# The last attention block rebuilt: heads in 32-row tiles, scores of two jobs together, maxima added by ones, division on queries, folded values

### What is the reference?

```python
query = hidden_states @ Wq
keyt = enc @ Wk
valt = enc @ Wv
hs = _mha(query, keyt, valt)                     # "main": 128 queries, 116 keys
ca_q1 = jnp.einsum('btc,th->bch', ca, Wq_ca)     # 96 rows
ca_q1 = ca_q1[:, indices, :]                     # repeated to 128 rows
ca_hs1 = _mha(ca_q1, residual, residual)         # "branch": 96 queries, 128 keys
ca_q2 = ca_hs1 @ Wq
ca_k2 = ca @ Wk_ca
ca_v2 = ca @ Wv_ca
ca_hs2 = _mha(ca_q2, ca_k2, ca_v2)               # 4 keys
out = hs + ca_hs2
out = out @ Wout + b_out
out = out + residual
```

### Which lines change?

All eight heads' scores of one kind (branch or main) go at once into two banks (X for the first scores, Y for the second). A head's queries and keys lie in 32 rows, so that four products of 32 rows, first scores of job i+1 and second scores of job i, stand on different row groups of TensorE. First scores have queries on the partitions and give only the maxima; second scores are computed again with keys on the partitions, and a product with ones adds the negated, transposed maximum before the exponential. Their numerators need no transpose. A column of ones in the values gives the sums; the weighted values are transposed, divided with queries on the partitions, and transposed back. The four-key values are multiplied by the output weights once, in the fold, so that a job's output is three products into one bank. GpSimd's block-diagonal keys and the copy of x fall away. The diff, cut to its core:

```diff
+    def tensor_outputs(pe):
+        pe.wait_ge(vT_ready, 2)
+        pe.wait_ge(k2_ready, 1)
+        for g in range(B // 4):
+            for s, (r0, r1, n) in enumerate(parts):
+                last = pe.matmul(BANK[:, D * g:D * g + D], vT[0:r1 - r0, s, 128 * g:128 * g + 128],
+                                 W.piece("wout_" + n, r1 - r0), start=(s == 0), stop=(s == 1))
+        last.then_inc(v2_done, 1)
+    def scalar_outputs(act):
+        act.wait_ge(v2_done, 1)
+        act.activation(v2[:, :, :], BANK[:, 0:2 * D].rearrange("p (g n) -> p g n", g=2), ACT.Copy).then_inc(v2_ready, 1)
...
+    X, Y = M.S1, M.S2
+    PV, TURN, MT, PRJ = M.ps[4:8]
+    xT_ps, sc_ps = MT[:, 256:512], TURN[0:C, 256:288]
     scale = DL ** -0.5
+    BRANCH, MAIN = 0, 1
+    queries, members = (C, N), (N, NE)
...
+        def exps(j, kind):
+            rows, cols = members[kind], queries[kind]
+            act.wait_ge(s2_done, 2 * j + kind + 1)
+            if j >= 1:
+                act.wait_ge(pv_done[kind], j)
+            act.activation(p[0:rows, kind, :].rearrange("p (n c) -> p n c", n=HL)[:, :, 0:cols],
+                           Y[0:rows, :].rearrange("p (n c) -> p n c", n=HL)[:, :, 0:cols], ACT.Exp).then_inc(p_ready, 1)
...
+        def reduce_max(j, kind):
+            rows, cols = queries[kind], members[kind]
+            dve.wait_ge(s1_done, 2 * j + kind + 1)
+            if j >= 1:
+                dve.wait_ge(max_turned, 2 * (j - 1) + kind + 1)
+            src = X[0:rows, :].rearrange("p (b k n) -> p b k n", b=2, k=4)[:, :, :, 0:cols]
+            to = negmax[0:rows, kind, :].rearrange("p (k b e) -> p b k e", k=4, b=2)[:, :, :, 0:1]
+            dve.tensor_reduce(to, src, AX.X, ALU.max, negate=True).then_inc(max_ready, 1)
+        def copy_max(j, kind):
+            cols = queries[kind]
+            dve.wait_ge(max_turned, 2 * j + kind + 1)
+            if kind == MAIN:
+                dve.wait_ge(turned, min(j + 3, B))
+            if j >= 1:
+                dve.wait_ge(s2_done, 2 * (j - 1) + kind + 1)
+            dve.tensor_copy(maxT[:, kind, :, 0:cols], MT[:, 0:256].rearrange("p (s n) -> p s n", s=2)[:, :, 0:cols])\
+               .then_inc(maxT_ready, 1)
+        def divide(j, kind):
+            rows = queries[kind]
+            dve.wait_ge(u_turned[kind], j + 1)
+            if kind == MAIN:
+                dve.wait_ge(sc_done, j + 1)
+            if j >= 1:
+                dve.wait_ge(a_turned[kind], j)
+            by_head = TURN[0:rows, 0:256].rearrange("p (n e) -> p n e", n=HL)
+            dve.reciprocal(rec[0:rows, kind, :].unsqueeze(2), by_head[:, :, DL:DL + 1]).then_inc(rec_ready[kind], 1)
+            dve.wait_ge(rec_ready[kind], j + 1)
+            dve.tensor_tensor(a[0:rows, kind, 0:D].rearrange("p (n e) -> p n e", n=HL), by_head[:, :, 0:DL],
+                              rec[0:rows, kind, :].unsqueeze(2).broadcast_to([rows, HL, DL]), ALU.mult)\
+               .then_inc(a_ready[kind], 1)
...
+        def scores(i, kind, half):
+            one, two = 0 <= i + 1 < B, 0 <= i < B
+            if half == 0 and one:
+                if i == -1 and kind == 0:
+                    pe.wait_ge(caq_loaded, 64)
+                pe.wait_ge(qk_ready, i + 2)
+                if 2 * (i + 1) + kind >= 1:
+                    pe.wait_ge(max_ready, 2 * (i + 1) + kind)
+            if half == 0 and two:
+                pe.wait_ge(maxT_ready, 2 * i + kind + 1)
+                if 2 * i + kind >= 1:
+                    pe.wait_ge(p_ready, 2 * i + kind)
+            if half == 1 and (one or two):
+                pe.wait_ge(half_done, 2 * (i + 1) + kind + 1)
+            firsts = (2 * half, 2 * half + 1)
+            seconds = (2 - 2 * half, 3 - 2 * half)
+            def sides(j, r, s):
+                rows = slice(32 * r, 32 * r + 32)
+                q = qk[rows, j % RING, T2 * s:T2 * s + T2]
+                k = keys[rows, j % RING, NE * s:NE * s + NE] if kind == MAIN else caq[rows, j, :]
+                return (q, k) if kind == MAIN else (k, q)
+            for s in range(S2):
+                for b in range(2):
+                    if one:
+                        r = firsts[b]
+                        q, k = sides(i + 1, r, s)
+                        last1 = pe.matmul(X[0:queries[kind], place(s, r):place(s, r) + members[kind]], q, k, start=True,
+                                          stop=True, tile_position=(32 * r, 0))
+                    if two:
+                        r = seconds[b]
+                        q, k = sides(i, r, s)
+                        pe.matmul(Y[0:members[kind], place(s, r):place(s, r) + queries[kind]], k, q, start=True,
+                                  stop=False, tile_position=(32 * r, 0))
+                if two:
+                    for r in seconds:
+                        rows = slice(32 * r, 32 * r + 32)
+                        last2 = pe.matmul(Y[0:members[kind], place(s, r):place(s, r) + queries[kind]],
+                                          ones[rows, 0:members[kind]], maxT[rows, kind, s, 0:queries[kind]], start=False,
+                                          stop=True, tile_position=(32 * r, 0))
+            if half == 1 and one:
+                last1.then_inc(s1_done, 1)
+            elif one and not two:
+                last1.then_inc(half_done, 1)
+            if two:
+                last2.then_inc(s2_done if half == 1 else half_done, 1)
+        def turn_max(j, kind):
+            rows = queries[kind]
+            pe.wait_ge(max_ready, 2 * j + kind + 1)
+            if 2 * j + kind >= 1:
+                pe.wait_ge(maxT_ready, 2 * j + kind)
+            if kind == BRANCH:
+                pe.wait_ge(xT_ready, 2 * min(j + 2, B))
+            for s in range(S2):
+                last = pe.transpose(MT[:, 128 * s:128 * s + rows], negmax[0:rows, kind, 128 * s:128 * s + 128],
+                                    M.ident[0:rows, 0:rows])
+            last.then_inc(max_turned, 1)
...
+        def turn_weighted(j, kind):
+            rows = queries[kind]
+            pe.wait_ge(u_ready[kind], j + 1)
+            if kind == MAIN:
+                pe.wait_ge(hsT_ready[BRANCH], j + 1)
+            elif j >= 1:
+                pe.wait_ge(hsT_ready[MAIN], j)
+            for slot in range(2):
+                last = pe.transpose(TURN[0:rows, 128 * slot:128 * slot + 128], u[:, kind, rows * slot:rows * slot + rows],
+                                    M.ident[:, :])
+            last.then_inc(u_turned[kind], 1)
+        def turn_back(j, kind):
+            rows = queries[kind]
+            pe.wait_ge(a_ready[kind], j + 1)
+            if kind == MAIN:
+                pe.wait_ge(max2_ready, 2 * (j + 1))
+            pe.transpose(TURN[0:LA, 0:rows], a[0:rows, kind, 0:LA], M.ident[0:rows, 0:rows])
+            pe.transpose(TURN[0:LA, 128:128 + rows], a[0:rows, kind, LA:2 * LA], M.ident[0:rows, 0:rows])\
+              .then_inc(a_turned[kind], 1)
...
+            pe.matmul(PRJ[:, 0:D], hsT[:, 0, :], wout_a, start=True, stop=False)
+            pe.matmul(PRJ[:, 0:D], hsT[0:LB, 1, :], wout_b, start=False, stop=False)
+            pe.matmul(PRJ[:, 0:D], p2T[mine, :], v2[mine, j // 4, :], start=False, stop=True,
+                      tile_position=(mine.start, 0)).then_inc(out_done, 1)
...
+            scores(i, BRANCH, 0)
+            at(weighted, i - 1, MAIN)
+            at(turn_back, i - 1, BRANCH)
+            at(turn_max, i, MAIN)
+            at(turn, i + 2)
+            scores(i, BRANCH, 1)
+            if i < 0:
                 between(pe)
-            at(turn_p, i, 0)
-            at(weighted, i - 1, 3)
-            at(turn_p, i, 1)
-            at(scores, i, 6)
+            at(turn_weighted, i - 1, MAIN)
+            at(scores2, i - 1)
+            at(project_out, i - 2)
+            scores(i, MAIN, 0)
+            at(turn_max, i + 1, BRANCH)
+            at(project_v, i + 1)
+            at(weighted, i, BRANCH)
+            at(turn_back, i - 1, MAIN)
+            scores(i, MAIN, 1)
+            at(turn_weighted, i, BRANCH)
             at(turn_p2, i - 1)
-            at(scores, i, 7)
-            at(turn_p, i, 2)
-            at(weighted2, i - 1)
-            at(weighted, i, 0)
-            if i != -1:
-                at(scores, i + 1, 0)
-            at(turn_rec1, i)
-            if i != -1:
-                at(scores, i + 1, 1)
             at(project_qk, i + 2)
-            at(scores, i + 1, 2)
-            at(weighted, i, 1)
-            at(scores, i + 1, 3)
-            at(project_out, i - 1)
-            at(turn, i + 3)
-            at(turn_rec, i)
-            at(scores2, i)
-            at(turn_p, i, 3)
-            if i != -2:
-                at(project_v, i + 2)
-            at(scores, i + 1, 4)
-            at(scores, i + 1, 5)
-            at(weighted, i, 2)
```

More of the change, by code:

```diff
@@ L881, in tensor_values @@
         pe.wait_ge(attn.x_ready, J)
[L882 to L886, removed]
+        for s, (r0, r1, _) in enumerate(parts):
```

(127 more changed lines are left out.)

433 lines of the change are left out of this document (132 added, 301 removed).

### What did one profiled run look like?

One profiled execution on the slowest core, in us unless ns is written; L12 is line 12 of the kernel. 1 busy time (PEld: TensorE's weight loads), 2 busy tenths in 40 slices (PEclk: granted clock), 3 DMA queues, 4 the chain that ended last, 5 costly groups with the idle time before them and its releaser, 6 DMA issues.

```text
span 305.1 us, 7344 instructions; the slowest of 8 cores (301.8 to 305.1 us)
## 1 busy us (share of the span) xinstructions
PE 284.9 (93%) x2604; PEld 201.7 (66%) x2604; DVE 184.1 (60%) x462; ACT 161.3 (53%) x520; POOL 141.7 (46%) x249
## 2 busy tenths in 40 slices
PE   7999889998999799999976899999999999999994
PEld 6844556574666566565545687887778877777673
DVE  4466756785968758777714441325656566666662
ACT  2223554654556444645444431247878677777761
POOL 4482677768987856657638611032303303203000
PEclk9986999999999979999999999999999999999997
DMA  6178000000000000000000000000000000000000
GB/s 147 50 189 279 0 3 3 9 0 2 2 2 1 2 3 1 2 2 2 1 2 0 0 2 0 1 2 0 2 0 16 11 2 13 1 12 13 0 14 24
DMA packets 3318, 6.23 MB, mean 20 GB/s; under 512 B 561, under 2 KB 2673, under 8 KB 3026
## 3 DMA queue, kind: packets, MB, share of 16 engines
q1 hardware_dynamic: 3282, 5.76, 6.9%
HBM read 5.10 MB, written 0.66 MB: 19 GB/s over the span
## 4 chain that ended last, share of the span: by engine, by line
PE 78%; POOL 10%; ACT 5%; issue 4%; DVE 1%; POOLq 0%; ACTq 0%
PE scores L728 11%; PE bank L766 6%; PE scores L1502 5%; PE scores L1499 5%; PE scores L1515 5%; PE bank L1087 4%; ACT pT_a L497 3%; PE bank L1552 3%; PE bank L215 3%; POOL blocks_a L388 3%; PE scores L741 3%; PE bank L1474 2%; PE bank L751 2%; PE scores L735 2%; PE bank L1585 2%
## 5 line engine op out<-in xcount | busy, mean ns | idle before, releaser
L497 ACT ACTIVATE pT_a<-scores 128x1024 f32<-128x1024 f32 (+1 forms) x40 | 41.0, 1026 | 50.4 <-PE scores L741 50.4
L554 DVE TENSOR_REDUCE negmax_a<-scores 128x8 f32<-128x1024 f32 (+1 forms) x40 | 47.5, 1188 | 26.1 <-PE scores L728 25.9
L1287 ACT ACTIVATE pT_a<-scores,negmax_l 128x116 f32<-128x116 f32 (+1 forms) x128 | 44.9, 356 | 7.6 <-DVE negmax_l L1353 6.4
L388 POOL TENSOR_TENSOR blocks_a<-qk_a,marks_sb 128x512 f32<-128x512 f32 (+1 forms) x32 | 33.0, 1030 | 25.7 <-ACT qk_a L469 22.4
L1353 DVE TENSOR_REDUCE negmax_l<-scores 96x2 f32<-96x256 f32 (+1 forms) x64 | 26.3, 410 | 28.4 <-PE scores L1499 15.4
L728 PE MATMUL scores<-blocks_a,qk_a 32*128 32x512 f32 (+1 forms) x128 | 38.2, 668 | 2.6 <-ACT pT_a L497 2.6
L735 PE MATMUL scores<-blocks_a,qk_a 32*128 32x512 f32 (+1 forms) x128 | 37.1, 653 | 0.2 <-ACT pT_a L497 0.2
L741 PE MATMUL scores<-maxB_a,all_ones_a 32*128 32x512 f32 (+1 forms) x80 | 33.4, 821 | 0.0
L562 DVE TENSOR_TENSOR maxB_a<-bank,marks_sb 64x512 fp32r<-64x512 f32 x40 | 27.4, 686 | 7.5 <-PE bank L751 6.8
L1234 POOL COPY xpad_l<-X 128x160 f32<-128x160 f32 x8 | 2.6, 320 | 53.2 <-PE bank L1552 53.2
L766 PEld LDWEIGHTS bank<-pT_a,vpad_a 128*32 128x32 f32 (+1 forms) x640 | 16.4, 111 | 14.0 <-issue 13.5
(11 more groups left out here) (198 smaller groups left out, 673.6 us busy)
## 6 DMA issues: line engine op xcount, KB each, us to landing
ff_pack_sb<-in_ff_pack SPq DMA_DIRECT2D x1, 1685.0 KB, 10.0
last_pack_sb<-in_last_pack SPq DMA_DIRECT2D x1, 1360.0 KB, 10.7
out<-yt_l SPq DMA_DIRECT2D x8, 80.0 KB, 1.6
X<-in_x SPq DMA_DIRECT2D x1, 480.0 KB, 5.2
self_pack_sb<-in_self_pack SPq DMA_DIRECT2D x1, 400.0 KB, 5.1
cross_pack_sb<-in_cross_pack SPq DMA_DIRECT2D x1, 400.0 KB, 3.6
ctxT<-in_ctxT SPq DMA_DIRECT2D x1, 360.0 KB, 3.1
X<-in_x SPq DMA_DIRECT2D x1, 160.0 KB, 2.4
```

Of the source, the lines that this page charges most:

```text
L388: pool.tensor_tensor(to[:, :, 0:nk], source.unsqueeze(1).broadcast_to(shape), mask.unsqueeze(2).broadcast_to(shape), ALU.mult).then_inc(re ...
L497: act.activation(pT[0:nk, n % AHEAD, :], S2[0:nk, :], ACT.Exp, scale=scale).then_inc(p_ready, 1)
L554: dve.tensor_reduce(to, src, AX.X, ALU.max, negate=True).then_inc(max_ready, 1)
L1287: last = act.activation(p[0:rows, u, c, at:at + cols], S[c % 2][0:rows, at:at + cols], ACT.Exp, bias=negmax[0:rows, m:m + 1], accum_out=su ...
```

### How fast was the old version?

| | us |
|---|---|
| median of 3 runs | 306.84 |
| lowest to highest | 306.19 to 308.16 |
| profiled execution, its own time | 306.83 |
| profiled execution, span of its slowest core | 305.1 |

### What happened to the run time?

Change in run time: +19.8%.

| | us |
|---|---|
| changed kernel, median of 4 runs | 369.27 |
| lowest to highest | 367.09 to 369.46 |
| before, median of 4 runs | 306.81 (306.19 to 308.16) |
| ratio, 95% interval | 1.1985 (1.1938 to 1.2033) |
| profiled execution, span of its slowest core | 367.6 |

The change makes the kernel 62 us slower, where 9 us less were forecast. The cores of the changed kernel (span, mean granted clock of TensorE; 1.0 is 2.4 GHz and 0.5 is 1.2 GHz) show where to look. Before, both dies had 0.977.

What follows compares the result with a forecast made beforehand. TensorE was taken to bound the last attention; 4.6 us for 7.3 us a job, with 1.1 us of waits, saves about 1.6 us, 13 us over eight, against some 4 us: 298 us, 290 to 306 eight times in ten.

Steps and rivals of the forecast that it cites:

- A job costs what TensorE must do for it: Last attention, about 205 us to the end: TensorE is the bound, 11.6 us a job, if other engines' chains stay hidden.
- the scores of a job were put at 4.0 us: Last attention: two row-tiled calls, 2.7 us at 1.36 us each, estimated at 4.0 us for smaller pieces with weight loads.
- The change was to remove 7.3 us of a job: Last attention, TensorE: first scores 2.55 us, main scores 2.4 us and sixteen transposes of numerators 2.3 us go.
- Eight more transposes: Last attention, each job: turning the weighted values there and back adds 1.1 us, at 0.15 us each.
- Output products and a halved projection: Last attention, each job: three output products in place of four and half a projection save about 0.5 us.
- The waits that remain: Last attention, each job: waits the new order does not cover, put at 1.1 us.
- A job was to take 1.6 us less: Last attention: 4.6 us for 7.3 us, with 1.1 us of waits, gains about 1.6 us a job, 13 us over eight.
- drain and fold 4 us more: End of kernel and fold: one more drain stage and the product of values and output weights cost some 4 us.
- The strongest way to the other side: Last attention: unhidden maxima and exponentials, two waits a job, small-tile loads; job 13 us, kernel about 318 us; slower by over 1%: 0.10.

### Why was the prediction wrong?

The forecast was 298 us (290 to 306), the chance of slower 0.10; 369.27 us was measured, 20% over the 306.81 us of before.

The main cause of the slowdown is the clock of TensorE. In the changed last attention its granted clock is 0.5 from about 210 us to the end, 1.2 GHz in place of 2.4, and a job takes 19.8 us where it took 12.17 us. The span of the slowest core grew by 62.5 us: 36.3 us between the first and the last result (73.2 to 109.5 us), and 26.2 us ahead of the first one. Of these 26.2 us, 4.6 lie ahead of the last attention, where this core spent 24 us at 0.5 and that of before 10 us. From the last product of the feed-forward to the first result it is 21.6 us more (46.8 against 25.2 us): about 6 us for the longer pipeline (a core that ran this stretch at 1.0, in a run with two full-array products a job added, took 31.4 us) and about 15 us for the lower clock, an estimate. That the clock is the cause was shown by adding work: five full-array products a job whose results nobody reads brought the clock to 1.0 and the kernel from 369.3 to 323.2 us. What lets the clock fall is foremost that the score products work on 32 rows each. With the same score products on all 128 rows, one after another, every wait in place, the steady jobs ran at 1.0 (all but 3.4 us on one core) and the kernel took 351.1 us; on 32 rows, one after another, it took 454.9 us at 0.5. The second part is a wait of 0.73 us a job: with it removed most cores climbed back to 1.0 within 17 to 34 us and held it, while one to three of eight spanned over 340 us and set the time at 357 to 360 us.

Step by step:

- A job costs what TensorE must do for it, as long as the new order hides the chains of the other engines. The bound was named rightly: TensorE bounds the last attention before and after. The step that failed stands here unspoken: every term was priced from rows at a granted clock of 1.0 and the same clock was taken for a last attention made of other work. Neither the sum nor the range had a term for the clock, and a job took 19.8 us at 0.5 where the same job at 1.0 would take about 11.9 us.
- The first attention does a row-tiled call in 1.36 us, so the scores of a job were put at 4.0 us. In the run with two full-array products put into the wait, on a core at 1.0, first scores, second scores and maxima of a job take 3.4 us, added up from start to start of the matmuls. The size was near. What the row did not tell is whether the clock holds under them. In the first attention, with 32-row products of 480 to 512 columns, the mean clock is 0.95 in both kernels (20 to 120 us); in the last attention, with 96 to 128 columns and other work around them, it is 0.5. Whether the shorter pieces or the mixture make this difference was not tried.
- The change was to remove 7.3 us of a job. It removed 5.9 us: from start to start the first branch scores took 2.0 us, the main scores 2.1 us and the transposes 1.9 us. The figure of 7.3 came from busy times of groups, and those of pipelined matmuls overlap the next group's by about 0.16 us each time. Nor was the job of before 11.6 us: the 46.5 us with four jobs in them reach into the thin end, and a steady job took 12.17 us.
- Eight more transposes were put at 1.1 us; 1.2 us were measured. Output products and a halved projection were to save 0.5 us; it was 0.1 us or less: the projection went from 0.44 to 0.38 us, and the three output products, of 100, 60 and 32 rows, take as long as the four of before (1.18 us, from start to start).
- The waits that remain were put at 1.1 us a job. There is one, 0.73 us idle and 1.0 us from one matmul's start to the next in place of 0.1. It was not the maxima or exponentials, but ScalarE's copy of a projection that stands directly ahead of its use. Reading the order of steps in the diff would have shown it.
- A job was to take 1.6 us less, drain and fold 4 us more. At 1.0 a job would take about 11.9 us, 0.3 us less than before, and 10.87 us with the wait out, 1.3 us less. The drain, from the last scores to the last result, takes 10.0 to 12.5 us on cores that ran at 1.0 up to it or nearly so, against 8.4 to 9.1 us before, and the opening stages take about 6 us more. With the wait out and full-array products added in the first three stages of the last attention only, the kernel took 314.6 us against 306.85 us; its cores that ran at 1.0 down to the last 7 us span 303 us, no less than cores of before (301.8 to 305.1 us). The added products account for about 3 us of that (34.3 against 31.4 us from the feed-forward's last product to the first result), an estimate. So even with its clock the change gains next to nothing, 1% at the most.
- The strongest way to the other side was put at 318 us and built on unhidden maxima and exponentials, which the trace does not show; the real way was not among the rivals. Its own figures, two more waits of 1.6 us in each of eight jobs, add up to 324 us, not 318.

The Trainium skill says on the page "TensorE: Matmul & The Clock Gate", section "What's actually happening", that a gate passes a part of TensorE's clock pulses and sets that part by how busy the engine has been, with 1.2 and 2.4 GHz as its levels. The traces agree on the two levels. They differ on "busy" as the profile counts it: with the wait removed, one core was busy in 40.00 of 40 us and stayed at 0.5, and the core beside it ran at 1.0 with 39.31. The measurement decides: busy time does not tell the clock.

The same page of the Trainium skill, section "Measured speedup vs the span model", gives 3.07 times for four row tiles with 512 columns. Here, at 1.0, the scores of a job take 3.4 us tiled and about 8.6 us on full rows (17.07 us less the 8.5 us of the rest of a job), 2.5 times with the smaller pieces. The gain in array time is real; it was paid for with the clock.

What stays open: how much of the array's rows, and in which mixture with other work, keeps 1.0. The runs show single mixtures on either side, and the runs with full rows, with 32 rows one after another and with five added products were executed once each. What decides whether a core that fell in the opening gets 1.0 back is open too; with the opening filled and the wait out none of eight fell before the end of the steady jobs.

### What carries over to other kernels?

Before packing small products into row tiles on an engine that already runs at a granted 1.0, count what the packing takes from the array: a term for the clock belongs in the sum and in the rivals, for at 0.5 a job took 66 to 81% longer in these runs, on everything the engine does and not only on the packed part. After such a change look at the clock of every core before anything else. If it fell, a cheap test is to put a few full-array products into the waits: when more work makes the kernel faster, the clock was the cause.

### What did the runs show of the hardware?

- With 32-row score products the granted clock stood at 0.5 even with the engine never idle (40.00 of 40 us busy), and with products strictly one after another (38.55 of 40 us busy). With the same number of products on 128 rows and 37.82 of 40 us busy it stood at 1.0.
- The same program ran at either level. With the wait taken out, cores of one execution ran the same steady jobs at 18.83 us (0.5) and at 10.87 us (1.0), for 60 us and more, and which cores did so changed from execution to execution. A core that had fallen did less in each microsecond and so was less likely to climb; that reason is argued, not shown.
- A job at 0.5 is not twice as long: 18.83 against 10.87 us is 1.73 times, and 30.86 us on one row group against 17.07 us on full rows 1.81 times.
- Four row tiles of 96 to 128 columns start within 0.02 us of each other, as those of 512 columns do in the first attention (62.48, 62.48, 62.49 and 62.49 us before). At 1.0 on core 4 of the changed kernel, first and second scores on four row groups:

```profile
302.47 0.34 PE L1465 MATMUL scores<-qk_l,caq_l 32*96 32x128 f32 x1
302.48 0.34 PE L1470 MATMUL scores<-caq_l,qk_l 32*128 32x96 f32 x1
302.49 0.34 PE L1465 MATMUL scores<-qk_l,caq_l 32*96 32x128 f32 x1
302.49 0.34 PE L1470 MATMUL scores<-caq_l,qk_l 32*128 32x96 f32 x1
302.66 0.27 PE L1465 MATMUL scores<-qk_l,caq_l 32*96 32x128 f32 x1
```

- Products of alternately 100 and 60 rows, which both kernels use for the projections, start 0.42 us apart for two instructions each (308.97, 309.39, 309.81 us below), 0.21 us an instruction. Of the four with 96 rows and 116 columns that follow, the second starts 0.20 us after the first and the others 0.11 us apart. Why was not tried.

```profile
308.97 0.49 PE L1422 MATMUL bank<-xT_l,last_pack_sb 100*128 100x128 f32 x2
309.39 0.49 PE L1423 MATMUL bank<-xT_l,last_pack_sb 60*128 60x128 f32 x2
309.81 0.49 PE L1422 MATMUL bank<-xT_l,last_pack_sb 100*128 100x128 f32 x2
310.22 0.48 PE L1423 MATMUL bank<-xT_l,last_pack_sb 60*128 60x128 f32 x2
310.64 0.70 PE L1425 MATMUL bank<-ctxT,last_pack_sb 96*128 96x116 f32 x4
```
